# Sixteen graphs through four GNN layers on one core: the edge chain of the last layer handed on tile by tile instead of graph by graph

## The chip, the cores and the metric

The program runs on one core of a Trainium2 chip. Five in-order engines work on it: TensorE (PE, with its weight loads PEld), VectorE (DVE), ScalarE (ACT), GpSimd (POOL) and the engine SP, which only issues DMAs. Each engine takes its instructions in the order in which they were written, and a wait on a semaphore holds everything behind it on that engine. The metric is the device time of one execution in microseconds. Before the change the median of three runs is 955.64 (953.63 to 957.01).

## The reference, cut to what matters

Input are 16 graphs `x` of 512 nodes with 128 features and one 512 x 512 matrix `adj`. Four layers follow each other, each wrapped as `x = layernorm(x + layer(x))`.

```
L0  gated graph recurrence, 5 steps: m = adj h;  z, r = sigmoid(...);  h = (1-z) h + z tanh(...)
L1  attention: softmax over masked leaky_relu(e_src[i] + e_dst[j]), then elu(attn h)
L2  Chebyshev: y = x W0 + adj x W1 + adj^2 x W2 + ...
L3  e = (x a_i)[i] + (x a_j)[j];  e = (e - mean) rsqrt(var) * adj + adj
    e = leaky(e);  alpha = softmax(e, axis=1);  x4 = layernorm(x + sigmoid(alpha x))
```

The change is in L3. There the softmax runs over the first index, so that with the matrix held transposed (`edge[j]`, j a tile of 128 columns) the maximum and the sum of a column lie along the free axis of one partition. Each of the four tiles j needs its own maximum, shift, exponentials, sum and reciprocal; the product with `x` then sums over all four.

## The kernel before, in words

The kernel has two parts. The first runs the recurrence L0 for all graphs in loops of four graphs. The second, from about 548 us, sends the graphs one after another through L1, L2 and L3. For this second part every engine has a table of stages (`ticks`, line 249): an opening, a steady tick that is repeated for seven values of t (5 to 11) with lags, so that `(weigh, 5)` at tick t means graph t-5, and a closing that lists the rest. The tables fix the order of instructions on each engine; the engines are tied together by semaphores alone. In a steady tick one graph leaves and one enters, and several are under way at different stages.

The stages that the text below names, for graph b: on PE `once`, `weigh` and `twice` (L609, 32 records) are the Chebyshev products, `pair_means` (L621), `pair_row` (L628) and `pair_sums` (L635) the means, the spread row and the variance of L3, `gather` (L643, 32 records) its last product; `prob_turns`, `attend` (L563), `project` belong to L1. On DVE `row_stats`, `row_means`, `row_spread` are the layernorm statistics, `normalise(b, 2)` (L1062) makes the nodes `x3N`, `pair_terms` (L1288) the eight dot products with a_i and a_j, `edge_scores(b, j)` (L1308) the scaled scores of tile j with the column maximum, `column_minima` (L1315) and `column_shifts` (L1320) the shift -max or -0.2 max, `leaky(b, j)` (L1325), `column_inverse` (L1330) the reciprocals. On ACT `normed` (L835) feeds the scores, `edge_exp(b, j)` (L843) takes the exponentials with the sum, `shares(b)` (L849) scales the nodes by the reciprocals into `yN`, `sigmoid` (L856), `normalise(b, 3)` (L761) the final layernorm. On POOL `root` (L1474) and `pair_root` take powers -0.5, and `x2_low(b)` (L1485) subtracts a 128 x 512 tile.

Before, the chain goes by graph: `column_minima` waits for all four score tiles, `column_inverse` for all four sums, `shares` makes four instructions behind one wait and signals once, and `gather` waits once and then runs 16 products, output tile by output tile. SP stores each graph with one DMA of 256 KB after the final layernorm on ACT.

Of the kernel before, what the change touches and what calls it, by code (L numbers as in the profile page):

```python
# [15 lines left out]
ALU = mybir.AluOpType  # L16
# [37 lines left out]
def build(nc, x_nat, x_tr, adj_nat, adj_tr, keep_pack, temp_pack, out):  # L54
# [7 lines left out]
    with ExitStack() as ctx:  # L62
# [117 lines left out]
        x1_done = norm_done[0]  # L180
        (maxima_ready, row_shift_ready, x1_turned, x1_copied, projection_ready, projection_copied, near_ready,
# [127 lines left out]
        def edges(b):  # L309
            return last_edge if b == B - 1 else usual_edge  # L310
# [17 lines left out]
        def _(sp):  # L328
# [28 lines left out]
            with sp.Fori(0, B, 1) as b:  # L357
                store(b)
            sp.wait_ge(stored, 16 * B)
# [3 lines left out]
        def _(pe):  # L363
# [273 lines left out]

            def gather(b):
                own = edges(b)
                wait(pe, shares_ready, b + 1)  # L640
                for i in range(NT):
                    for j in range(NT):
                        last = mm(own.pairs[:, i * D:(i + 1) * D], own.edge[j][:, i * P:(i + 1) * P], own.yN[:, j, :],  # L643
                                  start=(j == 0), stop=(j == NT - 1))
                last.then_inc(gathered_ready, 1)
# [5 lines left out]
                   (attend, 1, 0), (attend, 1, 1), (attend, 1, 2), (attend, 1, 3), (x2_turn, 0)),  # L651
                  ((pair_means, 6), (once, 5), (pair_sums, 6), (prob_turns, 3), (pair_row, 6),
                   (x1_turn, 2), (prob_turn_2, 3), (prob_turn_3, 3), (weigh, 5), (project, 2),
                   (attend, 3, 0), (near_row, 2), (twice, 5), (attend, 3, 1), (attend, 3, 2), (gather, 6),
                   (attend, 3, 3), (x2_turn, 4), (adj_square, 6)),
                  ((adj_square, 6), (pair_means, 6), (once, 7), (adj_square, 7), (adj_square, 8),
                   (pair_sums, 6), (adj_square, 9), (prob_turns, 9), (pair_row, 6), (x1_turn, 10),
                   (prob_turn_2, 9), (prob_turn_3, 9), (adj_square, 10), (adj_square, 11), (weigh, 7),
                   (project, 10), (adj_square, 12), (attend, 9, 0), (near_row, 10), (twice, 7),
                   (attend, 9, 1), (attend, 9, 2), (gather, 6), (attend, 9, 3), (pair_means, 7),  # L660
                   (pair_row, 7), (x2_turn, 8), (pair_sums, 7), (once, 8), (prob_turns, 10),
                   (prob_turn_2, 10), (x1_turn, 11), (weigh, 8), (prob_turn_3, 10), (project, 11),
                   (attend, 10, 0), (attend, 10, 1), (near_row, 11), (twice, 8), (attend, 10, 2),
                   (attend, 10, 3), (once, 9), (gather, 7), (prob_turns, 11), (prob_turn_2, 11),
                   (pair_means, 8), (x2_turn, 9), (x1_turn, 12), (prob_turn_3, 11), (pair_sums, 8),
                   (pair_row, 8), (project, 12), (attend, 11, 0), (near_row, 12), (weigh, 9),
                   (attend, 11, 1), (attend, 11, 2), (adj_square, 13), (twice, 9), (attend, 11, 3),
                   (once, 10), (gather, 8), (prob_turns, 12), (prob_turn_2, 12), (x2_turn, 10),
                   (x1_turn, 13), (pair_means, 9), (prob_turn_3, 12), (pair_row, 9), (project, 13),
                   (pair_sums, 9), (attend, 12, 0), (near_row, 13), (weigh, 10), (once, 11), (twice, 10),  # L670
                   (attend, 12, 1), (attend, 12, 2), (attend, 12, 3), (x1_turn, 14), (x2_turn, 11),
                   (gather, 9), (weigh, 11), (pair_means, 10), (prob_turns, 13), (pair_sums, 10),
                   (pair_row, 10), (prob_turn_2, 13), (project, 14), (prob_turn_3, 13), (twice, 11),
                   (near_row, 14), (once, 12), (attend, 13, 0), (attend, 13, 1), (attend, 13, 2),
                   (attend, 13, 3), (x1_turn, 15), (adj_square, 14), (gather, 10), (x2_turn, 12),
                   (pair_row, 11), (pair_means, 11), (prob_turns, 14), (pair_sums, 11), (prob_turn_2, 14),
                   (prob_turn_3, 14), (project, 15), (weigh, 12), (attend, 14, 0), (near_row, 15),
                   (attend, 14, 1), (attend, 14, 2), (attend, 14, 3), (twice, 12), (once, 13),
                   (gather, 11), (prob_turns, 15), (x2_turn, 13), (prob_turn_2, 15), (pair_means, 12),
                   (pair_row, 12), (prob_turn_3, 15), (pair_sums, 12), (weigh, 13), (attend, 15, 0),  # L680
                   (attend, 15, 1), (attend, 15, 2), (attend, 15, 3), (twice, 13), (once, 14),
                   (gather, 12), (adj_square, 15), (x2_turn, 14), (once, 15), (pair_means, 13),
                   (pair_row, 13), (x2_turn, 15), (pair_sums, 13), (weigh, 14), (weigh, 15), (twice, 14),
                   (twice, 15), (gather, 13), (pair_means, 14), (pair_row, 14), (pair_sums, 14),
                   (pair_means, 15), (pair_row, 15), (pair_sums, 15), (gather, 14), (gather, 15)))
# [3 lines left out]
        def _(act):  # L689
# [67 lines left out]
            def normalise(b, i):  # L757

                wait(act, centre_ready[i], b + 1)
# [85 lines left out]

            def shares(b):
                wait(act, column_inv_ready, b + 1)
# [5 lines left out]
            def sigmoid(b):  # L853
# [5 lines left out]
                   (line_exps, 0, 1), (line_exps, 0, 2), (line_exps, 0, 3), (x1_cols, 2),  # L859
                   (prob_cols, 0, 0), (prob_cols, 0, 1), (prob_cols, 0, 2), (prob_cols, 0, 3),  # L860
                   (line_exps, 1, 0), (adj2_rows, 0), (line_exps, 1, 1), (line_exps, 1, 2),
                   (line_exps, 1, 3), (elu_exp, 0), (projected, 2), (adj2_rows, 1), (prob_cols, 1, 0),
                   (prob_cols, 1, 1), (prob_cols, 1, 2), (prob_cols, 1, 3), (line_exps, 2, 0),
                   (x2_high, 0), (line_exps, 2, 1), (line_exps, 2, 2), (line_exps, 2, 3), (x2_cols, 0),
                   (u_cols, 0), (prob_cols, 2, 0), (prob_cols, 2, 1), (prob_cols, 2, 2), (adj2_rows, 2),
                   (prob_cols, 2, 3), (adj2_rows, 3), (adj2_rows, 4), (x1_cols, 3), (elu_exp, 1),
                   (g_rows, 0), (projected, 3)),
                  ((line_exps, 2, 0), (x2_high, 4), (line_exps, 2, 1), (sigmoid, 6), (line_exps, 2, 2),
                   (line_exps, 2, 3), (x2_cols, 4), (elu_exp, 3), (u_cols, 4), (prob_cols, 2, 0),
# [678 lines left out]
```

## Time and profile before

| what | value |
|---|---|
| median of three runs | 955.64 us |
| the profiled execution, its own time | 957.48 us |
| its span, first to last instruction | 955.7 us |
| granted TensorE clock, mean | 0.984 |
| PE busy | 913.8 us, 96% |
| DVE busy | 832.7 us, 87% |
| ACT busy | 670.9 us, 70% |
| POOL busy | 104.0 us, 11% |

The profiled execution lies 1.84 us above the median of the runs. How to read the views used below: the view of stretches gives, for each stretch, its length, the busy time of each engine with the count of instructions, and the granted clock (1.00 is 2.4 GHz, 0.50 is 1.2 GHz). The timeline gives start, duration, engine, line, operation, output and inputs; a count x32 merges a run of equal instructions, and a bracket at the end gives the idle time in front and what ended it.

### The profile page before, as it was taken

What the parts mean: (1) busy time and instruction counts of PE and PEld (TensorE: products, weight loads), DVE (VectorE), ACT (ScalarE), POOL (GpSimd) and SP (SyncE); (2) the same over time, 40 slices, a digit from 0 to 9 for tenths busy, and PEclk for the clock granted to TensorE, in tenths of its full rate; (3) what the DMA queues carried; (4) which work ended last, traced back from release to release, by engine and by line L of the source; (5) the groups of instructions that cost most, each with busy time, mean ns of one, the idle gap of its engine ahead of it and who ended that gap; (6) DMA issues with size and microseconds to landing.
All of it is one profiled execution on the core that took longest, in us unless ns stands there. A gap on an engine that the chain in (4) does not pass through costs nothing.

```text
span 955.7 us, 16235 instructions
## 1 busy us (share of the span) xinstructions
PE 913.8 (96%) x5230; PEld 787.1 (82%) x5230; DVE 832.7 (87%) x2480; ACT 670.9 (70%) x1241; POOL 104.0 (11%) x100
## 2 busy tenths in 40 slices
PE   8999999999999999999999989899999999999964
PEld 6888888888888888888888658799999999988864
DVE  5888889888888888888888887899999999899884
ACT  4666666666666666666666476788998888788656
POOL 0000000000000000000000011122222222221311
PEclk9999999999999999999999999999999999999986
DMA  9000001000010000010000000000000000000000
GB/s 342 15 1 0 0 11 34 1 0 0 0 34 11 0 0 0 11 33 1 0 0 0 1 1 1 1 13 12 12 13 12 13 12 12 12 1 13 12 23 33
DMA packets 6822, 16.54 MB, mean 17 GB/s; under 512 B 752, under 2 KB 752, under 8 KB 6256
## 3 DMA queue, kind: packets, MB, share of 16 engines
q1 hardware_dynamic: 6768, 15.87, 4.6%
q8 instruction: 28, 0.46, 0.2%
q14 instruction: 26, 0.21, 0.1%
HBM read 11.67 MB, written 4.19 MB: 17 GB/s over the span
## 4 chain that ended last, share of the span: by engine, by line
PE 74%; DVE 16%; ACT 4%; issue 4%; POOL 1%; DMA 1%; SPq 0%; POOLq 0%; ACTq 0%; DVEq 0%
PE bank L375 8%; PE bank L378 8%; PE bank L376 8%; PE bank L423 6%; PE bank L425 6%; PE bank L424 6%; PE bank L383 4%; PE bank L609 4%; PE bank L368 4%; PE bank L370 4%; PE bank L369 4%; PE bank L643 2%; PE bank L595 2%; PE bank L597 2%; PE bank L539 2%
## 5 line engine op out<-in xcount | busy, mean ns | idle before, releaser
L1474 POOL TENSOR_TENSOR rstd<-var_eps,minus_half 128x4 f32<-128x4 f32 x64 | 73.3, 1147 | 742.6 <-DVE var_eps L1029 701.1
L375 PE MATMUL bank<-adjT_hi,hN 128*128 128x512 f32 x380 | 150.6, 396 | 0.2 <-issue 0.2
L376 PE MATMUL bank<-adjT_lo,hN 128*128 128x512 f32 x380 | 149.2, 393 | 0.0
L720 ACT ACTIVATE work<-bank,bias_r 128x512 f32<-128x512 f32 x80 | 55.2, 690 | 108.1 <-PE bank L425 108.1
L378 PE MATMUL bank<-adjT_hi,hN 128*128 128x512 f32 x380 | 102.7, 392 | 0.0
L691 ACT ACTIVATE mT_hi<-bank 128x512 fp32r<-128x512 f32 x80 | 47.9, 599 | 52.9 <-PE bank L378 52.9
L375 PEld LDWEIGHTS bank<-adjT_hi,hN 128*128 128x128 f32 x380 | 72.1, 190 | 15.1 <-issue 0.4
L378 PEld LDWEIGHTS bank<-adjT_hi,hN 128*128 128x128 f32 x380 | 71.9, 189 | 15.1
L376 PEld LDWEIGHTS bank<-adjT_lo,hN 128*128 128x128 f32 x380 | 72.1, 190 | 14.7
L1158 DVE TENSOR_TENSOR work<-work,state 128x512 f32<-128x512 f32 x80 | 55.4, 692 | 25.0 <-ACT work L729 24.9
L423 PE MATMUL bank<-mT_hi,w_hi 128*128 128x512 f32 x160 | 69.3, 433 | 0.0
L643 PE MATMUL bank<-yN,edge 128*128 128x128 f32 x480 | 58.9, 283 | 10.9 <-ACT yN L849 10.9
L926 DVE TENSOR_TENSOR hN<-bank,hN 128x512 fp32r<-128x512 f32 x64 | 44.2, 691 | 27.8 <-ACT hN L691 27.8
L643 PEld LDWEIGHTS bank<-yN,edge 128*128 128x128 f32 x480 | 57.3, 199 | 12.1 <-ACT yN L849 12.0
L691 ACT ACTIVATE parts<-work 128x512 fp32r<-128x512 f32 x80 | 50.6, 633 | 20.0 <-DVE work L1149 20.0
L425 PE MATMUL bank<-mT_lo,w_hi 128*128 128x512 f32 x160 | 62.9, 393 | 0.0
L926 DVE TENSOR_TENSOR parts<-work,parts 128x512 fp32r<-128x512 f32 x80 | 55.4, 692 | 8.6 <-ACT parts L691 0.9
L424 PE MATMUL bank<-mT_hi,w_lo 128*128 128x512 f32 x160 | 62.7, 392 | 0.0
L715 ACT ACTIVATE work<-bank,bias_z 128x512 f32<-128x512 f32 x80 | 55.2, 690 | 6.5 <-PE bank L425 2.7
L563 PE MATMUL bank<-gatN,work 128*128 128x128 f32 x480 | 59.5, 275 | 0.0
L1149 DVE SCALAR_TENSOR_TENSOR work<-work,state 128x512 f32<-128x512 f32 x80 | 55.3, 692 | 4.5 <-ACT work L720 2.1
L1162 DVE SCALAR_TENSOR_TENSOR work<-work 128x512 f32<-128x512 f32 x80 | 55.4, 692 | 2.7
(252 smaller groups left out, 2351.8 us busy)
## 6 DMA issues: line engine op xcount, KB each, us to landing
state<-x_tr SPq DMA_DIRECT2D x16, 256.0 KB, 2.7
out<-x_all SPq DMA_DIRECT2D x16, 256.0 KB, 2.0
x_all<-x_nat SPq DMA_DIRECT2D x3, 1024.0 KB, 14.4
x_all<-x_nat SPq DMA_DIRECT2D x4, 256.0 KB, 7.7
adjT<-adj_tr SPq DMA_DIRECT2D x4, 256.0 KB, 5.2
edge<-adj_nat SPq DMA_DIRECT2D x1, 1024.0 KB, 10.5
work<-temp_pack SPq DMA_DIRECT2D x1, 512.0 KB, 8.0
work<-temp_pack SPq DMA_DIRECT2D x1, 384.0 KB, 7.1
```

The source lines that it names most:

```text
L375: mm(psum, xN_hi[:, j, :], aT_hi[:, j, :], start=(j == 0), stop=False)
L376: mm(psum, xN_hi[:, j, :], aT_lo[:, j, :], start=False, stop=False)
L378: last = mm(psum, xN_lo[:, j, :], aT_hi[:, j, :], start=False, stop=(j == NT - 1))
L423: mm(psum, wt_hi, mv_hi, start=start, stop=False, skip_group_check=True)
L424: mm(psum, wt_lo, mv_hi, start=False, stop=False, skip_group_check=True)
L425: return mm(psum, wt_hi, mv_lo, start=False, stop=stop, skip_group_check=True)
L563: last = mm(line(b).out[:, i * D:(i + 1) * D], line(b).turned[j][:, i * P:(i + 1) * P], of_graph(gatN)[:, j, 0:D], start=(j == 0), stop=(j ...
L643: last = mm(own.pairs[:, i * D:(i + 1) * D], own.edge[j][:, i * P:(i + 1) * P], own.yN[:, j, :], start=(j == 0), stop=(j == NT - 1))
L691: return nc.scalar.activation(dst, src, ACT.Copy)
L926: return tt(dst, whole, hi.bitcast(F32), ALU.subtract)
L1158: tt(dh[:, slot.i], th[:, slot.i], hT[slot.s], ALU.subtract).then_inc(dh_ready, 1)
L1474: nc.gpsimd.tensor_tensor(rstd[i][:, :], var_eps[i][:, :], minus_half[:, :], ALU.pow).then_inc(rstd_ready[i], 1)
```

## The change

What is by graph before is by tile after, for every graph (`BY_TILE = 0`). `column_minima` becomes four `column_minimum_of(b, j)`, each on one column and waiting for its own score tile; `column_shifts` four `column_shift_of`; `column_inverse` four `column_inverse_of`. `edge_exp(b, j)` waits for the shift of its own tile, `share_of(b, j)` for its own reciprocal and signals itself, and `gather_of(b, j)` waits for one share and adds that tile's part to all four output tiles. Graph 15's final layernorm moves from ACT (with `centres` on DVE) to `last_rows` on DVE, which signals after each tile, and its store becomes two DMAs of 128 KB. All the tables of order are new.

```diff
+        BY_TILE = 0
+        def signals(b):
+            return min(b, BY_TILE) + max(0, b - BY_TILE) * NT
...
-            with sp.Fori(0, B, 1) as b:
+            with sp.Fori(0, B - 1, 1) as b:
                 store(b)
-            sp.wait_ge(stored, 16 * B)
+            half = NT // 2
+            for t in (0, half):
+                sp.wait_ge(last_tiles_done, t + half)
+                sp.dma_start(out[:, B - 1:B, t:t + half], x_all[:, B - 1:B, t:t + half]).then_inc(stored, 16)
+            sp.wait_ge(stored, 16 * (B + 1))
...
+            def gather_of(b, j):
...
+                own = edges(b)
+                wait(pe, shares_ready, signals(b) + j + 1)
+                for i in range(NT):
+                    last = mm(own.pairs[:, i * D:(i + 1) * D], own.edge[j][:, i * P:(i + 1) * P], own.yN[:, j, :],
+                              start=(i + j == 0), stop=(j == NT - 1), skip_group_check=True)
+                if j == NT - 1:
+                    last.then_inc(gathered_ready, 1)
...
             def edge_exp(b, j):
-                if j == 0:
-                    wait(act, column_shift_ready, b + 1)
+                if j == 0 or b >= BY_TILE:
+                    wait(act, column_shift_ready, signals(b) + j + 1)
...
+            def share_of(b, j):
...
+                wait(act, column_inv_ready, signals(b) + j + 1)
+                nc.scalar.activation(edges(b).yN[:, j, :], of_graph(x3N)[:, j, :], ACT.Copy,
+                                     scale=edges(b).col_inv[:, j:j + 1]).then_inc(shares_ready, 1)
...
+            def last_rows(b):
+                if b < B - 1:
+                    return
+                wait(dve, rstd_ready[3], b + 1)
+                for t in range(NT):
+                    ts(one(b)[:, t, :], edges(b).x4pre[:, t, :], moments[3][:, t, 0:1], rstd[3][:, t:t + 1],
+                       ALU.subtract, ALU.mult).then_inc(last_tiles_done, 1)
...
+            def column_minimum_of(b, j):
...
+                wait(dve, edge_scores_ready, b * NT + j + 1)
+                at = slice(j, j + 1)
+                ts(edges(b).col_neg[:, at], edges(b).col_max[:, at], -1.0, None, ALU.mult).then_inc(minima_ready, 1)
+            def column_shift_of(b, j):
...
+                wait(dve, minima_ready, signals(b) + j + 1)
+                at = slice(j, j + 1)
+                stt(edges(b).col_shift[:, at], edges(b).col_max[:, at], -SLOPE, edges(b).col_neg[:, at], ALU.mult,
+                        ALU.min).then_inc(column_shift_ready, 1)
+            def column_inverse_of(b, j):
...
+                wait(dve, edge_exps_ready, b * NT + j + 1)
+                at = slice(j, j + 1)
+                nc.vector.reciprocal(edges(b).col_inv[:, at], edges(b).col_sum[:, at]).then_inc(column_inv_ready, 1)
...
-                   (attend, 3, 0), (near_row, 2), (twice, 5), (attend, 3, 1), (attend, 3, 2), (gather, 6),
+                   (twice, 5), (attend, 3, 1), (attend, 3, 2), (gather_of, 6, 0), (gather_of, 6, 1),
```

The first place is DVE in a steady tick, from the last score tile of a graph to the next graph's attention scores (`state<-bank,mask`); `edge` is the score matrix. Before:

```order
L1308 ISA edge,col_max_a<-scaled,adjT 128x512 [waits normed_ready]
L1308 ISA col_max_a 128x1
L1325 SCALAR_TENSOR_TENSOR edge<-edge 128x512 [waits edge_scores_ready]
L1315 TENSOR_SCALAR col_neg_a<-col_max_a 128x4 [waits edge_scores_ready]
L1019 BN_AGGR moments<-stats 128x2 [waits norm_chain1]
L1019 BN_AGGR moments<-stats 128x2 x3
L1320 SCALAR_TENSOR_TENSOR col_shift_a<-col_max_a,col_neg_a 128x4 [waits minima_ready]
L1325 SCALAR_TENSOR_TENSOR edge<-edge 128x512 [waits edge_scores_ready]
L1226 RECIPROCAL row_inv_a<-row_sum_a 128x4 [waits probs_ready]
L1325 SCALAR_TENSOR_TENSOR edge<-edge 128x512 [waits edge_scores_ready] x2
L1190 ISA state,row_max_a<-bank,mask 128x512 [waits near_ready]
```

The same place after, from behind the third score tile on:

```order
L1083 TENSOR_SCALAR var_eps<-moments 128x4 [waits norm_chain1]
L1383 TENSOR_SCALAR col_neg_a<-col_max_a 128x1 [waits edge_scores_ready]
L1391 SCALAR_TENSOR_TENSOR col_shift_a<-col_max_a,col_neg_a 128x1 [waits minima_ready]
L1373 ISA edge,col_max_a<-scaled,adjT 128x512 [waits normed_ready]
L1373 ISA col_max_a 128x1
L1419 SCALAR_TENSOR_TENSOR edge<-edge 128x512 [waits edge_scores_ready] x2
L1383 TENSOR_SCALAR col_neg_a<-col_max_a 128x1 [waits edge_scores_ready]
L1419 SCALAR_TENSOR_TENSOR edge<-edge 128x512 [waits edge_scores_ready]
L1110 SCALAR_TENSOR_TENSOR centre<-moments,rstd 128x4 [waits rstd_ready3]
L1419 SCALAR_TENSOR_TENSOR edge<-edge 128x512 [waits edge_scores_ready]
L1391 SCALAR_TENSOR_TENSOR col_shift_a<-col_max_a,col_neg_a 128x1 [waits minima_ready]
L1400 RECIPROCAL col_inv_a<-col_sum_a 128x1 [waits edge_exps_ready]
```

The minimum and the shift now stand between the score tiles, for two of the four tiles directly behind each other; the fourth shift and the first reciprocal come behind the last leaky tile.

The second place is DVE in the same tick, from the Chebyshev statistics of one graph (`stats<-bank`) to its `x2N` rows. Before:

```order
L1330 RECIPROCAL col_inv_a<-col_sum_a 128x4 [waits edge_exps_ready]
L1198 TENSOR_TENSOR s_max_a<-gatN,row_max_a 128x4 [waits projection_copied,scores_ready]
L1204 SCALAR_TENSOR_TENSOR shift_a<-s_max_a 128x4 [waits maxima_ready]
L1029 TENSOR_SCALAR var_eps<-moments 128x4 [waits norm_chain1]
L1211 TENSOR_TENSOR bias_a<-gatN,shift_a 128x4 [waits row_shift_ready]
L1212 SCALAR_TENSOR_TENSOR bias_s_a<-gatN,shift_a 128x4
L1010 BN_STATS stats<-bank 128x6 [waits y_ready,norm_done2]
L1010 BN_STATS stats<-bank 128x6 x3
L1019 BN_AGGR moments<-stats 128x2 [waits norm_chain2]
L1019 BN_AGGR moments<-stats 128x2 x3
L1027 TENSOR_SCALAR var_eps<-moments 128x4 [waits norm_chain2]
L1068 TENSOR_SCALAR x2N<-x2pre,moments,rstd 128x128 [waits x2_lo_ready,x2_turned,rstd_ready1]
```

After:

```order
L1064 BN_STATS stats<-bank 128x6 x3
L1400 RECIPROCAL col_inv_a<-col_sum_a 128x1 [waits edge_exps_ready]
L1263 TENSOR_TENSOR s_max_a<-gatN,row_max_a 128x4 [waits projection_copied,scores_ready]
L1073 BN_AGGR moments<-stats 128x2 [waits norm_chain2]
L1073 BN_AGGR moments<-stats 128x2 x3
L1400 RECIPROCAL col_inv_a<-col_sum_a 128x1 [waits edge_exps_ready]
L1269 SCALAR_TENSOR_TENSOR shift_a<-s_max_a 128x4 [waits maxima_ready]
L1400 RECIPROCAL col_inv_a<-col_sum_a 128x1 [waits edge_exps_ready]
L1081 TENSOR_SCALAR var_eps<-moments 128x4 [waits norm_chain2]
L1276 TENSOR_TENSOR bias_a<-gatN,shift_a 128x4 [waits row_shift_ready]
L1277 SCALAR_TENSOR_TENSOR bias_s_a<-gatN,shift_a 128x4
L1133 TENSOR_SCALAR x2N<-x2pre,moments,rstd 128x128 [waits x2_lo_ready,x2_turned,rstd_ready1]
```

Three reciprocals and the attention shifts have moved from ahead of the statistics to between the statistics and `x2N`.

The third place is ACT in the same tick, from the edge exponentials to the attention exponentials (`work<-state`). Before:

```order
L843 ACTIVATE edge,col_sum_a<-edge,col_shift_a 128x512 [waits leaky_ready,column_shift_ready]
L843 ACTIVATE edge,col_sum_a<-edge,col_shift_a 128x512 [waits leaky_ready] x3
L761 ACTIVATE x_all<-x4pre,centre,rstd 128x128 [waits centre_ready3]
L761 ACTIVATE x_all<-x4pre,centre,rstd 128x128 x3
L849 ACTIVATE yN<-work,col_inv_a 128x128 [waits column_inv_ready]
L849 ACTIVATE yN<-work,col_inv_a 128x128 x3
L784 ACTIVATE work<-state,bias_a 128x512 [waits shifts_ready]
```

After:

```order
L879 ACTIVATE edge,col_sum_a<-edge,col_shift_a 128x512 [waits leaky_ready,column_shift_ready]
L887 ACTIVATE yN<-work,col_inv_a 128x128 [waits column_inv_ready]
L879 ACTIVATE edge,col_sum_a<-edge,col_shift_a 128x512 [waits leaky_ready,column_shift_ready]
L797 ACTIVATE x_all<-x4pre,centre,rstd 128x128 [waits centre_ready3]
L797 ACTIVATE x_all<-x4pre,centre,rstd 128x128 x3
L879 ACTIVATE edge,col_sum_a<-edge,col_shift_a 128x512 [waits leaky_ready,column_shift_ready] x2
L887 ACTIVATE yN<-work,col_inv_a 128x128 [waits column_inv_ready] x3
L820 ACTIVATE work<-state,bias_a 128x512 [waits shifts_ready]
```

The first share stands between the first and the second exponential, and the final layernorm of the older graph has moved in front of the third.

## Rows read from the trace of the kernel before

**Rows 1.** Stretches: length, busy (count) PE, PEld, DVE, ACT, POOL; clock, DMA share, GB/s.

```profile
615.63:747.67 132.04, 131.72 (x1011) 125.42 (x1009) 129.57 (x584) 117.94 (x250) 32.24 (x30) 1.00 0.03 11
747.67:891.10 143.43, 138.07 (x1051) 129.35 (x1050) 134.48 (x579) 118.70 (x252) 34.97 (x31) 1.00 0.03 11
891.10:956.00 64.90, 42.09 (x281) 38.50 (x279) 44.21 (x218) 39.08 (x93) 12.83 (x13) 0.81 0.07 25
```

**Rows 2.** Timeline of PE, one steady tick: start, duration, line, output and inputs.

```profile
637.63 3.74 PE L609 MATMUL bank<-gN,adj2T 128*128 128x128 f32 x32
...
659.63 3.74 PE L609 MATMUL bank<-gN,adj2T 128*128 128x128 f32 x32
...
669.90 0.29 PE L621 MATMUL bank<-pq_cols_a,mean_of 128*128 128x8 f32 x2
```

**Rows 3.** Timeline of DVE in the same tick.

```profile
662.69 0.16 DVE L1198 TENSOR_TENSOR s_max_a<-gatN,row_max_a 128x4 f32<-128x4 f32 x1
662.89 0.16 DVE L1204 SCALAR_TENSOR_TENSOR shift_a<-s_max_a 128x4 f32<-128x4 f32 x1
662.97 0.16 DVE L1029 TENSOR_SCALAR var_eps<-moments 128x4 f32<-128x4 f32 x1
...
663.48 0.89 DVE L1010 BATCH_NORM_STATS2 stats<-bank 128x6 f32<-128x128 f32 x4 [0.16 <-PE bank L609]
...
667.36 0.86 DVE L1288 CUSTOM_DVE_ANT_0 product<-work,a_i_row 128x128 f32<-128x128 f32 x1
...
668.15 0.28 DVE L1288 CUSTOM_DVE_ANT_0 product<-work,a_i_row 128x128 f32<-128x128 f32 x1
```

**Rows 4.** Timeline of POOL and DVE, around two instructions of L1485.

```profile
666.79 1.28 POOL L1485 TENSOR_TENSOR hN<-x2N,hN 128x512 fp32r<-128x512 f32 x1 [0.65 <-ACT hN L691]
...
868.05 1.27 POOL L1485 TENSOR_TENSOR hN<-x2N,hN 128x512 fp32r<-128x512 f32 x1 [8.01 <-ACT hN L691]
...
868.14 1.20 DVE L1198 TENSOR_TENSOR s_max_a<-gatN,row_max_a 128x4 f32<-128x4 f32 x1
```

**Rows 5.** Timeline of ACT in a steady tick.

```profile
661.80 1.64 ACT L761 ACTIVATE x_all<-x4pre,centre,rstd 128x128 f32<-128x128 f32 x4
663.34 1.27 ACT L849 ACTIVATE yN<-work,col_inv_a 128x128 f32<-128x128 f32 x4
664.50 0.71 ACT L784 ACTIVATE work<-state,bias_a 128x512 f32<-128x512 f32 x1
...
680.97 0.72 ACT L843 ACTIVATE edge<-edge,col_shift_a 128x512 f32<-128x512 f32 x1
```

**Rows 6.** Timeline from the Chebyshev product of graph 13 to the normalised rows of graph 14.

```profile
887.37 3.74 PE L609 MATMUL bank<-gN,adj2T 128*128 128x128 f32 x32
...
901.22 0.28 PE L621 MATMUL bank<-pq_cols_a,mean_of 128*128 128x8 f32 x2
...
907.93 0.69 DVE L1325 SCALAR_TENSOR_TENSOR edge<-edge 128x512 f32<-128x512 f32 x1
...
909.51 1.89 DVE L1325 SCALAR_TENSOR_TENSOR edge<-edge 128x512 f32<-128x512 f32 x3
...
913.39 0.89 DVE L1010 BATCH_NORM_STATS2 stats<-bank 128x6 f32<-128x128 f32 x4
...
914.98 1.01 POOL L1474 TENSOR_TENSOR rstd<-var_eps,minus_half 128x4 f32<-128x4 f32 x1 [1.10 <-DVE var_eps L1027]
916.02 0.76 DVE L1062 TENSOR_TENSOR work<-bank,rstd 128x256 f32<-128x256 f32 x2 [1.12 <-POOL rstd L1474]
```

**Rows 7.** Timeline of the last gathers and of the end.

```profile
936.41 6.32 PE L643 MATMUL bank<-yN,edge 128*128 128x128 f32 x32 [9.46 <-ACT yN L849]
...
942.57 3.74 PE L643 MATMUL bank<-work,state 128*128 128x128 f32 x32
...
948.69 0.87 DVE L1010 BATCH_NORM_STATS2 stats<-spare_x4pre 128x6 f32<-128x128 f32 x4 [1.02 <-ACT x_all L761]
...
951.50 1.65 ACT L761 ACTIVATE x_all<-spare_x4pre,centre,rstd 128x128 f32<-128x128 f32 x4 [2.84 <-DVE centre L1045]
```

More of the change, by code:

```diff
@@ L656, in _ @@
[L656 to L685, printed above, removed]
@@ new lines, in _ @@
+                   (attend, 1, 0), (attend, 1, 1), (attend, 1, 2), (attend, 1, 3), (x2_turn, 0), (once, 0),
+                   (prob_turns, 2), (prob_turn_2, 2), (x1_turn, 3), (weigh, 0)),
+                  ((adj_square, 6), (prob_turn_3, 3), (project, 2), (attend, 3, 0), (near_row, 2),
+                   (twice, 5), (attend, 3, 1), (attend, 3, 2), (gather_of, 6, 0), (gather_of, 6, 1),
+                   (gather_of, 6, 2), (gather_of, 6, 3), (x2_turn, 4), (attend, 3, 3), (pair_means, 5),
+                   (once, 4), (pair_sums, 5), (prob_turns, 2), (prob_turn_2, 2), (x1_turn, 1),
+                   (pair_row, 5), (weigh, 4)),
@@ L757, in normalise @@
             def normalise(b, i):
+                if b == B - 1:
+                    return
                 wait(act, centre_ready[i], b + 1)
@@ L1057, in normalise @@
                     wait(dve, x4pre_ready, b)
[L1058 removed]
+                    wait(dve, shares_ready, signals(b - 1))
                 if i == 2:
@@ L1317, in column_shifts @@
             def column_shifts(b):
+                if b >= BY_TILE:
+                    return
                 wait(dve, minima_ready, b + 1)
@@ L1328, in column_inverse @@
             def column_inverse(b):
+                if b >= BY_TILE:
+                    return
                 wait(dve, edge_exps_ready, b * NT + NT)
@@ new lines, in _ @@
+                   (probabilities, 0, 1), (last_group, 0, 4), (last_group, 1, 1), (last_group, 1, 4),
+                   (probabilities, 0, 2), (probabilities, 0, 3), (scores, 1), (row_maxima, 1),
+                   (row_shifts, 1), (shifts, 1), (last_group, 0, 5), (probabilities, 1, 0),
+                   (probabilities, 1, 1), (row_inverse, 0), (scaled_rows, 0), (probabilities, 1, 2),
+                   (elu_relu, 0), (elu_residual, 0), (row_stats, 0, 1), (probabilities, 1, 3),
+                   (row_means, 0, 1), (row_spread, 0, 1), (scores, 2), (row_maxima, 2), (row_shifts, 2),
@@ new lines, in _ @@
+                   (shifts, 2), (row_inverse, 1), (normalise, 0, 1), (probabilities, 2, 0),
+                   (probabilities, 2, 1), (probabilities, 2, 2), (last_group, 1, 0), (probabilities, 2, 3),
+                   (row_inverse, 2), (last_group, 0, 6), (last_group, 2, 1), (scaled_rows, 1),
+                   (last_group, 1, 2), (elu_relu, 1), (elu_residual, 1), (last_group, 1, 3),
+                   (row_stats, 1, 1), (row_means, 1, 1), (row_spread, 1, 1), (last_group, 1, 5),
+                   (last_group, 2, 0), (last_group, 2, 2), (scores, 3), (last_group, 2, 4)),
```

485 lines of the change are left out of this document (286 added, 199 removed).

## The prediction

> **What bounds the kernel now.** I read the stretches first, to see which engine fills which part, then the timelines of one steady tick on PE, DVE, POOL and ACT, then the last 65 us. The first part, up to 548 us, is not touched by the change. The first of the seven steady ticks still fills up; in the six others (615.63 to 747.67) PE is busy 131.72 of 132.04 us, and DVE 129.57 [rows 1]: PE sets the pace, and DVE lies only 2% below it. The tick is 22.00 us long, from one `twice` to the next (637.63 to 659.63) [rows 2]. In the closing (747.67 to 891.10) PE is still busy 138.07 of 143.43 us, DVE 134.48; in the last stretch neither fills the time (PE 42.09, DVE 44.21 of 64.9), the clock falls to 0.81 on average, and the order of dependent work sets the end [rows 1].
>
> So there are two questions: what the finer hand-over saves in the last 65 us, and what it costs DVE in the ticks before, where DVE has next to no room.
>
> **The change in the steady ticks.** Per graph three DVE instructions become twelve: nine more. A small instruction that does not depend on the one in front of it occupies DVE for 0.08 us (662.89 to 662.97), one that does for 0.20 (662.69 to 662.89) [rows 3]. One column costs what four do: 512 columns take 0.69 us in `leaky` [rows 6], so three columns are some 4 ns. Nine at 0.08 are 0.72 us. In two of four tiles minimum and shift stand directly behind each other, 0.12 more each: 0.24. Against that, reciprocals now fill dependent gaps, that of the attention shift (0.12) and three or four like it around the statistics: about 0.5 back. Net +0.4 us per graph; the bounds are 0.2 (all gaps filled) and 0.96 (none).
>
> The Trainium skill bears on this place (Perfetto Trace Analysis, Optimizing Scalar/DVE Operations): each DVE operation on SBUF carries about 60 ns of access overhead, so grouping helps where the engine is saturated, while breaking up instructions helps where it is not and others wait for it. By its figure the nine cost 0.54 us, an estimate, against 0.72 by the rows. Its second half speaks for the change in the last 65 us, its first half against it in the ticks.
>
> A second term is POOL's `x2_low`. While it runs (666.79, 1.28 us), the first dot product of `pair_terms` takes 0.86 us in place of 0.28 and ends just as POOL does [rows 3, 4]; even a four-column instruction (868.14) is held for 1.20 us behind it [rows 4]. All six full ticks show that 0.58 us hold. `x2_low` follows `x2N` by way of a copy on ACT. Before, ACT starts the two attention exponentials at 664.50 and is through when `x2N` is [rows 5]. After, the attention shifts stand directly in front of `x2N`, so that the exponentials (0.71 each, a little less from start to start) run beside it and the copy comes 0.3 to 0.7 us later. `x2_low` then falls wholly onto `pair_terms`: the hold goes from 0.58 towards its 1.28. Bounds: -0.58 (it slips off) and +0.7; I take +0.3.
>
> The third term is ACT's new place in the loop. `share_of(b, 0)` stands behind the first exponential and waits until DVE has done the last leaky tile and the reciprocal; only then follow exponential (0.7), final layernorm (1.54, from 661.80 to 663.34) and two exponentials (1.4) [rows 5]: with the share 4.0 us until DVE may take the fourth reciprocal, behind which its statistics chain is queued. DVE has 3.9 us of work in between (four attention scores, statistics). Bounds 0 and 0.4; I take 0.2.
>
> DVE's room is what it idles: 0.16 shown in front of the statistics, with rounding 0.2 us of the 22.00 [rows 3]. So the tick grows by 0.4 + 0.3 + 0.2 - 0.2 = 0.7 us and DVE becomes its bound. The loop through PE says the same: from the end of `twice` (663.3) to `pair_means` (669.90) [rows 2] pass 6.6 us, which PE fills exactly with `attend`, `gather` and turns, while DVE goes from the statistics to the end of `pair_terms`, just in time. What is put into that DVE stretch (three reciprocals, the attention shifts, the longer hold) comes out at `pair_means` at once. Six ticks: 6 x 0.7 = +4.2 us. From the bounds: 0, when the order hides everything, to 1.9 a tick or 11.
>
> **The closing.** PE idles 143.43 - 138.07 = 5.4 us here [rows 1], all that a finer hand-over can return. DVE's +0.4 for six graphs is 2.4, of which some fits into its 9 us of idle time. The bounds are -5.4 and +2.7; nothing tells them apart, and I take 0.
>
> **The last 65 us.** Gains, per chain: `gather` begins with the first share, so that behind the last only a quarter of it is left: of 3.6 us at full clock 2.7 fall away. The round through the reciprocal (0.45) is hidden for three tiles. At the very end graph 15's statistics waited 1.02 us for ACT's layernorm of graph 14, which now is long done, and four DVE instructions of about 0.26 replace `centres` and 1.65 us on ACT, 0.75 less [rows 7]. The store is two halves, of which the second is issued as late as the whole would be; I count it at nothing.
>
> Against them stands the new order. Before, graphs 14 and 15 went through the edge chain together; after, 14 is a full chain ahead. From one `pair_means` to the next I add up: 6.7 us to the first leaky tile (901.22 to 907.93), 2.5 for the leaky tiles, 0.9 statistics, 0.7 until POOL starts, 1.0 POOL, 0.8 `normalise` [rows 6], 1.8 `pair_terms` (eight at 0.28 less their overlap): 14.4 us. Between them stand the shift pairs, reciprocals and neighbours' statistics, and one `normalise` of graph 15: 1.1 to 3.1 us, an estimate. So 17.5 from 13 to 14 and 15.5 from 14 to 15. From there to the end of the last `gather`: 6.7 again, 0.7 for its shift pairs and 1.3 for the half clock, 0.6 leaky, four exponentials with shares at 1.0 and three rounds through DVE at 0.5, 2.0 for a quarter of a gather at half clock with its latency (6.32 / 4 = 1.6) [rows 7]: 16.8. Then 7.7 to the end, before 9.4 (946.3 to 955.7). `pair_means` 13 came 10.1 us after `twice` 13 (891.1 to 901.22); `once` 15 and a turn leave that stretch (3.3) and half of `attend` 15 enters it (1.8), both estimates: 8.6. The sum from the end of `twice` 13 is 66.1, less the 1.8 of `attend`, which before ran ahead of `twice` 13: 64.3, against 955.7 - 891.1 = 64.6 [rows 6]. So the longer queue takes the gains back: -0.3 us. The bounds are -4.9 (all four gains, no cost) and +4 (another 2 us for each of the two periods).
>
> **Sum.** 957.48 + 4.2 + 0 - 0.3 = 961.4 us for the profiled execution; it lies 1.84 above the median of the runs shown, so 959.5 for the median.
>
> **The rivals.**
> - *The tick stays at 22.00.* For it: POOL's hold depends on where `x2_low` falls, and 0.4 us would nearly fit. Against it: DVE's room is 0.2 us. Then only the tail is left: 955.3.
> - *Faster: the hand-over by tile takes over in the tail.* The place is the last graph: gather beside shares (2.7), reciprocal round (0.45), layernorm wait (1.0), DVE in place of ACT (0.75): 4.9 us, with the tick unchanged: 957.48 - 4.9 - 1.84 = 950.7. It decides if DVE is not late in the single chains of 14 and 15. For it: PE waited 9.46 us for the shares of graph 14 [rows 7]; against it: the single chain is counted at 15.5 to 17.5 us.
> - *The chain one behind another costs more.* The steady loss and another 4 us in the tail: 963.5. DVE's row of twelve small dependent steps would be drawn out by exactly what is in front of them.
>
> **How the numbers follow.** A measurement of this kernel tells about 0.3%, 2.9 us, from no change: below 952.8 is faster, above 958.5 slower. The forecast (DVE bounds the tick) has 0.44, its own range 956.5 to 963.5; the tick at 22.00 has 0.22; the faster rival 0.22; the drawn-out chain 0.12. Of the forecast's part 0.08 lies below 958.5. That makes slower 0.48, the same 0.30, faster 0.22. The extremes of all bounds are 945 and 974; the range that leaves two in ten out is 949.5 to 967.5.
>
> **What would show it.** Right: `twice` starts 22.4 to 23.2 us apart in the steady ticks, PE shows idle time in front of `pair_means`, the first dot product takes over 0.86 us, and ACT waits about 1 us in front of the first share. In the tail `pair_means` of 13, 14 and 15 lie 15 to 18 us apart. Wrong: starts of `twice` 22.0 apart kill the first term, and a last stretch from `twice` 13 under 60 us kills the third.

## The result, and the profile after

The changed kernel takes 962.84 us (median of five runs, 960.53 to 963.24), the kernel before 955.34 beside it (five runs, 953.63 to 957.01): 1.0069 of before, 95% interval 1.0052 to 1.0086. It is slower, by 5.0 to 8.2 us. The prediction had 959.5, with 949.5 to 967.5 around it, and slower as the likeliest of the three outcomes.

The profiled execution took 962.61 us, with a span of 960.8, 5.1 more than that of before. First the stretches of the changed kernel, cut at the same events as before; columns as in [rows 1].

```profile
615.65:752.42 136.77, 133.39 (x1011) 125.82 (x1009) 134.70 (x636) 119.60 (x250) 30.81 (x30) 1.00 0.03 11
752.42:896.08 143.66, 138.76 (x1036) 129.00 (x1035) 136.74 (x640) 119.76 (x256) 31.19 (x30) 0.99 0.03 12
896.08:960.80 64.72, 43.92 (x297) 39.10 (x295) 48.80 (x245) 37.47 (x86) 16.42 (x15) 0.90 0.06 21
```

The six full ticks hold 4.73 of the 5.1 us: 136.77 in place of 132.04, with DVE busy 134.70. The closing and the last stretch (64.72 us, before 64.6 to the end of the span) lie within 0.3 us of before, although DVE does 2.3 and 4.6 us more in them. The last stretch had the higher granted clock, 0.90 in place of 0.81 [rows 1], and is no shorter for it. Then the timelines of one tick: PE, POOL, DVE and ACT, each with start, duration, line, operation, output and inputs, and in brackets the idle time and what ended it.

```profile
661.03 3.74 PE L620 MATMUL bank<-gN,adj2T 128*128 128x128 f32 x32
672.07 0.39 PE L632 MATMUL bank<-pq_cols_a,mean_of 128*128 128x8 f32 x2 [0.62 <-DVE pq_cols_a L1353]
683.88 3.74 PE L620 MATMUL bank<-gN,adj2T 128*128 128x128 f32 x32
...
669.10 1.27 POOL L1620 TENSOR_TENSOR hN<-x2N,hN 128x512 fp32r<-128x512 f32 x1 [1.35 <-ACT hN L725]
...
666.09 0.13 DVE L1400 RECIPROCAL col_inv_a<-col_sum_a 128x1 f32<-128x1 f32 x1
666.14 0.14 DVE L1269 SCALAR_TENSOR_TENSOR shift_a<-s_max_a 128x4 f32<-128x4 f32 x1
666.43 0.16 DVE L1400 RECIPROCAL col_inv_a<-col_sum_a 128x1 f32<-128x1 f32 x1
...
669.15 1.37 DVE L1353 CUSTOM_DVE_ANT_0 product<-work,a_i_row 128x128 f32<-128x128 f32 x1
670.45 0.28 DVE L1353 CUSTOM_DVE_ANT_0 product<-work,a_i_row 128x128 f32<-128x128 f32 x1
...
662.34 0.40 ACT L887 ACTIVATE yN<-work,col_inv_a 128x128 f32<-128x128 f32 x1 [1.21 <-DVE col_inv_a L1400]
```

`twice` now starts every 22.85 us (661.03 to 683.88; the first of the six ticks has 22.53), and PE stands 0.62 us in front of `pair_means`, where it did not stand before [rows 2]. POOL's `x2_low` runs 669.10 to 670.37, and the first dot product, begun at 669.15, ends only behind it, at 670.52: 1.37 us, in place of 0.86 [rows 3]. The fourth reciprocal starts 0.29 us behind the instruction ahead of it. ACT waits 1.21 us in front of the first share. The tick, PE's wait, the dot product and ACT's wait stand in the prediction's list of what would show it.

The last stretch in the changed kernel, the rows that answer to [rows 6, 7]:

```profile
892.24 3.84 PE L620 MATMUL bank<-gN,adj2T 128*128 128x128 f32 x32
904.38 0.39 PE L632 MATMUL bank<-pq_cols_a,mean_of 128*128 128x8 f32 x2
922.40 0.28 PE L632 MATMUL bank<-pq_cols_a,mean_of 128*128 128x8 f32 x2
937.88 0.39 PE L632 MATMUL bank<-pq_cols_b,mean_of 128*128 128x8 f32 x2 [0.16 <-DVE pq_cols_b L1353]
947.84 5.67 PE L656 MATMUL bank<-work,state 128*128 128x128 f32 x32 [8.04 <-ACT work L887]
...
954.97 0.87 DVE L1064 BATCH_NORM_STATS2 stats<-spare_x4pre 128x6 f32<-128x128 f32 x4
957.58 1.11 DVE L1102 TENSOR_SCALAR x_all<-spare_x4pre,moments,rstd 128x128 f32<-128x128 f32 x4 [1.12 <-POOL rstd L1609]
```

The three `pair_means` of graphs 13, 14 and 15 lie 18.0 and 15.5 us apart: the edge chains run one behind the other. Behind the last one the finer hand-over does work: `gather` of 15 starts at 947.84, while ACT still makes exponentials (it takes 5.67 us, with waits for the shares and a mean granted clock of 0.66 in these 5.67 us), and the statistics of graph 15 no longer wait for ACT's layernorm.

### The profile page after: what moved, and what is told of

The parts are those of the page before. It is cut to its first block, busy times and chain, and to the rows that moved or that the text cites. A ratio compares the mean times of both kernels' runs of the same rounds, so it can differ in the third digit from the quotient of the medians.

```text
span 960.8 us, 16422 instructions
## 1 busy us (share of the span) xinstructions
PE 917.0 (95%) x5230; PEld 787.8 (82%) x5230; DVE 844.7 (88%) x2627; ACT 672.0 (70%) x1237; POOL 103.7 (11%) x100
## 4 chain that ended last, share of the span: by engine, by line
PE 66%; DVE 22%; ACT 5%; issue 4%; POOL 1%; DMA 1%; SPq 0%; POOLq 0%; DVEq 0%; ACTq 0%
PE bank L386 8%; PE bank L387 8%; PE bank L389 8%; PE bank L434 6%; PE bank L436 6%; PE bank L435 6%; PE bank L394 4%; PE bank L379 4%; PE bank L381 4%; PE bank L380 4%; DVE product L1353 3%; DVE edge L1373 3%; DVE edge L1419 2%; PE bank L620 2%; DVE stats L1064 2%
## 5 line engine op out<-in xcount | busy, mean ns | idle before, releaser
L1609 POOL TENSOR_TENSOR rstd<-var_eps,minus_half 128x4 f32<-128x4 f32 x64 | 71.1, 1117 | 735.7 <-DVE var_eps L1083 659.8
L620 PE MATMUL bank<-gN,adj2T 128*128 128x128 f32 x480 | 56.4, 276 | 1.5 <-ACT gN L725 1.4
```

The lines of the kernel that those rows point to most:

```text
L620: last = mm(psum, adj2T[:, j, t * P:(t + 1) * P], edges(b).gN[:, j, :], start=False, stop=(j == NT - 1), skip_group_check=True)
L1609: nc.gpsimd.tensor_tensor(rstd[i][:, :], var_eps[i][:, :], minus_half[:, :], ALU.pow).then_inc(rstd_ready[i], 1)
```

## Experiments

Beside the comparison of times, each verdict rests on the time from one `twice` to the next (the tick) and on the tail, here the time from the start of `twice` 13 to the end of the span: 68.3 us before (955.7 - 887.37), 68.6 after (960.8 - 892.24). The first part, which no kernel changes, differs by up to 2 us between profiled executions (the first `twice` starts at 590.2 to 592.4), so that ticks and tails tell more than spans.

**The hold alone taken away.** POOL's instruction in the changed kernel cut to a quarter, for graphs 1 to 7:

```diff
-                nc.gpsimd.tensor_tensor(own.x2_lo, own.x2N[:, :, :], own.x2_hi.bitcast(F32),
+                at = slice(0, 1) if 1 <= b <= 7 else slice(0, NT)
+                nc.gpsimd.tensor_tensor(own.x2_lo[:, at], own.x2N[:, at, :], own.x2_hi[:, at].bitcast(F32),
```

> The changed kernel, with x2_low of graphs 1 to 7 cut to one tile of four (128 x 128 in place of 128 x 512; three tiles of the low part keep older numbers). Theory A, that DVE's stretch from the end of twice to the end of pair_terms sets the tick and POOL's hold on the first dot product (1.37 us in place of 0.28) is the larger part of what it grew: the first dot product falls under 0.6 us, twice starts come 22.0 to 22.2 apart in place of 22.85, PE's idle time in front of pair_means (0.6 a tick) is gone, and the time falls by 4 to 5 us, to about 958. Theory B, that the twelve small instructions set it, and that what the hold gives back is waited away elsewhere (for the fourth reciprocal, or ACT): ticks stay over 22.6 and the time over 961.5.

Measured: 954.36 us, 0.9984 of before (0.9970 to 0.9998). POOL and DVE in one tick, and two `twice` starts:

```profile
663.80 0.46 POOL L1621 TENSOR_TENSOR hN<-x2N,hN 128x128 fp32r<-128x128 f32 x1 [1.34 <-ACT hN L725]
...
663.86 0.55 DVE L1353 CUSTOM_DVE_ANT_0 product<-work,a_i_row 128x128 f32<-128x128 f32 x1
...
655.75 3.74 PE L620 MATMUL bank<-gN,adj2T 128*128 128x128 f32 x32
677.76 3.74 PE L620 MATMUL bank<-gN,adj2T 128*128 128x128 f32 x32
```

The dot product falls from 1.37 to 0.55 and the tick from 22.85 to 22.0, nearly the same; PE no longer waits in front of `pair_means`. Theory A's price of the tick holds. All twelve small instructions are still there, and so is the wait for the fourth reciprocal, so theory B falls. The tick comes back to 22.0 all the same because the edit takes more of the hold away than had grown: 0.55 lies 0.31 below the 0.86 of before.

The time was missed: it fell by 8.5 us, not by 4 to 5. The six ticks hold 4.7 of it (132.04 in place of 136.77). Another 2.4 lie in the first of the seven ticks (21.53 in place of 23.91, at a granted clock of 1.00 in place of 0.93), 1.1 from the last of them to `twice` 13, and the first `twice` started 1.45 us sooner, within the spread named above. How much of these is the hold and how much the clock is not shown.

**DVE relieved at another place.** In the changed kernel, two leaky tiles of graphs 0 to 6 on half their columns:

```diff
-                stt(edges(b).edge[j], edges(b).edge[j], SLOPE, edges(b).edge[j], ALU.mult,
+                at = slice(0, 256) if b <= 6 and j < 2 else slice(0, 512)
+                stt(edges(b).edge[j][:, at], edges(b).edge[j][:, at], SLOPE, edges(b).edge[j][:, at], ALU.mult,
```

> The changed kernel, with leaky tiles 0 and 1 of graphs 0 to 6 on half of their columns (the other half is left as it is): DVE has about 0.6 us less per tick, outside the stretch from twice to pair_terms. Theory S, that DVE's whole work sets the tick wherever it lies: 22.85 falls to about 22.25 and the time to about 959.2. Theory A, that only the stretch behind the end of twice counts, since DVE waits there for PE (0.13 us a tick): starts stay at 22.8 or more, DVE idles 0.6 us longer in front of the Chebyshev statistics, and the time stays at 962.5 to 963.

Measured: 960.43 us, 1.0035 of before (1.0020 to 1.0049), ticks of 22.52. Both theories were half right. Groups of instructions in the six ticks (busy time and mean ns, then idle time in front and its end); the first line is the changed kernel's, the others are this run's, with DVE's fourth reciprocal:

```profile
L1064 DVE BATCH_NORM_STATS2 stats<-bank 128x6 f32<-128x128 f32 x24 | 5.3, 284 | 0.9 <-PE bank L620 0.2
...
L1064 DVE BATCH_NORM_STATS2 stats<-bank 128x6 f32<-128x128 f32 x24 | 5.3, 285 | 4.1 <-PE bank L620 4.1
L632 PE MATMUL bank<-pq_cols_a,mean_of 128*128 128x8 f32 x12 | 2.3, 266 | 1.8 <-DVE pq_cols_a L1353 1.8
...
664.77 0.14 DVE L1269 SCALAR_TENSOR_TENSOR shift_a<-s_max_a 128x4 f32<-128x4 f32 x1
664.83 0.15 DVE L1400 RECIPROCAL col_inv_a<-col_sum_a 128x1 f32<-128x1 f32 x1
```

In the changed kernel DVE waited only 0.2 us for `twice` in all six ticks: its whole work set the 22.85. Relieved, it comes down 0.33 a tick and then meets the second limit, the loop through PE: DVE now waits 0.68 a tick (4.1 / 6) for `twice`, and PE 0.3 (1.8 / 6) for `pair_terms`. From there on only the stretch between the two counts. The fourth reciprocal starts 0.06 us behind its neighbour, where the changed kernel had 0.29: its wait for the exponential was 0.23 us.

**The small instructions alone.** The order of before, with each by-graph stage of graphs 0 to 13 replaced by its four tile-wise ones in place, as `(column_inverse, 6)` by `(column_inverse_of, 6, 0)` to `(column_inverse_of, 6, 3)`.

> The kernel before in its own order, with minimum, shift, reciprocal, share and gather of graphs 0 to 13 each replaced by four in place, one tile and one signal each. If the nine small instructions cost what the prediction says (nine at 0.08 us, none in a dependent gap, less 0.2 of room), the tick grows from 22.00 to 22.4 to 22.6 and the time by 2.5 to 4.5 us over before. If what the tick grew by was the new order's alone (the hold, the place of the shifts), ticks stay at 22.0 to 22.1 and the time within 1 us of before.

Measured: 956.73 us, 0.9999 of before (0.9986 to 1.0012), ticks of 22.25 in five of six (DVE shows no wait, the first dot product takes 0.85 as before). The tick fell between the two expectations: nine instructions cost 0.25 us a tick and used up the wait of about 0.2 in front of the statistics, 0.45 in all. Over the ticks that is 1.2 us, too little for the comparison of times.

**The hold alone added.** The order of before, with one stage of ACT moved in the steady tick:

```diff
-                  ((line_exps, 2, 0), (x2_high, 4), (line_exps, 2, 1), (sigmoid, 6),
+                  ((line_exps, 2, 0), (line_exps, 2, 1), (x2_high, 4), (sigmoid, 6),
```

> The kernel before, with one edit of order: in the steady tick ACT makes the copy for x2_low (x2_high) behind the second pair of attention exponentials in place of the first, about 1.2 us later. No instruction is added. Theory A, that a later x2_low holds the dot products for its whole length and DVE's room of 0.2 us does not cover it: a dot product of 1.2 to 1.4 us, ticks of 22.3 to 22.6, and 2 to 3.5 us over before. Theory B, that small instructions are the cost and the hold is not: ticks of 22.0, and the time within 1 us of before.

Measured: 959.50 us, 1.0032 of before (1.0017 to 1.0047). POOL, DVE and PE in one tick:

```profile
667.83 1.34 POOL L1485 TENSOR_TENSOR hN<-x2N,hN 128x512 fp32r<-128x512 f32 x1 [1.52 <-ACT hN L691]
...
667.75 0.29 DVE L1288 CUSTOM_DVE_ANT_0 product<-work,a_i_row 128x128 f32<-128x128 f32 x1
667.96 1.35 DVE L1288 CUSTOM_DVE_ANT_0 product<-work,a_i_row 128x128 f32<-128x128 f32 x1
...
670.44 0.39 PE L621 MATMUL bank<-pq_cols_a,mean_of 128*128 128x8 f32 x2 [0.21 <-DVE pq_cols_a L1288]
```

The product that was already under way when POOL started was not held; the next one was, for all of POOL's time. Not an instruction was added, and the hold's growth (1.35 - 0.86 = 0.49) comes out whole in the tick: 22.50 in all but the first. Theory A stands. DVE's wait in front of the statistics covered nothing of it: they start 0.30 us behind the instruction ahead of them (663.35 to 663.65), and before 0.32 (663.16 to 663.48).

**The hold taken away from the kernel before**, by the same edit as in the first experiment.

> The kernel before, with x2_low of graphs 1 to 7 cut to one tile of four (three tiles of the low part keep older numbers). If PE alone sets the tick of before, the hold on the first dot product (0.86 us) shrinks and nothing else moves: ticks stay at 22.00, DVE idles 0.3 to 0.6 us more in front of the Chebyshev statistics, the time stays within 1 us of before. If the hold is part of what sets it: ticks under 21.7 and 2 to 3 us off the time.

Measured: 954.41 us, 0.9977 of before (0.9963 to 0.9992), ticks of 21.80: between the two expectations, and an answer about PE. PE in the kernel before, from its variance product to the turns, behind DVE's last tile of probabilities (`state<-work`), and the same place here:

```profile
672.45 0.69 DVE L1221 SCALAR_TENSOR_TENSOR state<-work 128x512 f32<-128x512 f32 x1
672.87 0.28 PE L635 MATMUL bank<-pq_squares_a,mean_of 128*128 128x1 f32 x2
673.20 0.33 PE L539 MATMUL bank<-keep,state 128*128 128x128 f32 x1
```

```profile
670.73 0.69 DVE L1221 SCALAR_TENSOR_TENSOR state<-work 128x512 f32<-128x512 f32 x1
671.74 0.28 PE L635 MATMUL bank<-pq_squares_a,mean_of 128*128 128x1 f32 x2
671.87 0.31 PE L539 MATMUL bank<-keep,state 128*128 128x128 f32 x1
```

The turns of the attention rows start 0.33 us behind the variance product before, 0.13 without the hold; every other group of PE's instructions takes the same within 0.03. The 0.20 was a wait that no bracket shows, since matmul records overlap (those of `twice` last 0.275 us each, and 32 of them take 3.74): DVE's tile ended 0.06 us ahead of the turns before (673.14), and 0.45 ahead of them here (671.42). PE's own floor is 21.80 or less, not 22.00.

**By graph in the new order.** The changed kernel, with graphs 0 to 6 by graph, each stage where the fourth tile's stood.

> The changed kernel in its own order, with graphs 0 to 6 by graph again: one minimum, shift, reciprocal, group of shares and gather, each at the place where the fourth tile's stood; graphs 7 to 15 by tile. If the nine small instructions cost 0.3 us a tick in this order (the tick's growth of 0.85 and the room of 0.2, less 0.51 of hold and 0.22 of waiting for the fourth reciprocal), and the loop from twice through pair_terms stands right below, ticks come to 22.5 to 22.6, and the time falls by about 2 us against the changed kernel, to 960.5 to 961.5. If the small instructions are most of it: ticks of 22.2 or less and 958.5. If the hand-over by graph delays ACT's chain, the fourth reciprocal and the shares: ticks of 22.85 or more.

Measured: 970.35 us, 1.0142 of before (1.0115 to 1.0169), ticks of 23.65. The last possibility came: 23.65, where 22.85 or more was written. The waits of the six ticks (total, times, longest):

```profile
ACT edge L881 <- DVE col_shift_a L1418: 9.2, 6, 1.6
PE bank L668 <- ACT yN L897: 8.5, 6, 1.5
```

ACT waits 1.5 us a tick for the whole graph's shift, and PE 1.4 for the shares. In the new order the tiles are worth 0.8 us a tick; it is built for them. The cost of tiles and that of the order can therefore not be added up as if they were independent.

**The last graph by graph.** The changed kernel, with graph 15 alone by graph.

> The changed kernel in its own order, with graph 15 alone by graph again (one minimum, shift, reciprocal, group of shares and gather, each at the place of the fourth tile's). The prediction counted the finer hand-over behind the last reciprocal at 2.7 us for the gather and 0.45 for the reciprocals' round. If that holds, the stretch from pair_means 15 to the end, 22.9 us in the changed kernel, becomes 25.5 to 27, and the time 965.5 to 967. If the gather of the last graph is hidden anyway (its clock, or ACT's exponentials are what the end waits for): under 23.8 us and under 964.

Measured: 966.12 us, 1.0108 of before (1.0081 to 1.0136). `gather` of 15 begins behind the last share and takes 5.3 us:

```profile
936.52 0.39 PE L632 MATMUL bank<-pq_cols_b,mean_of 128*128 128x8 f32 x2 [0.16 <-DVE pq_cols_b L1357]
...
950.41 5.26 PE L668 MATMUL bank<-work,state 128*128 128x128 f32 x32 [11.96 <-ACT work L897]
```

From `pair_means` 15 to the end it is 26.5 us (963.0 - 936.52) in place of 22.9: the finer hand-over behind the last graph is worth 3.6, where the prediction had 2.7 + 0.45. The mean granted clock from there to the end is 0.69, in the changed kernel 0.73, so that a small part of the 3.6 may be the clock's.

**The end alone.** The order and stages of before; only graph 15's last layernorm on DVE, with two stores.

> The kernel before with the end alone changed: graph 15 normalised on DVE, two stores of 128 KB. The prediction counted 0.75 us for DVE in place of centres and ACT, and 1.02 for the statistics' wait on ACT's layernorm of graph 14; in this order that wait stands. So: 0.5 to 0.8 us less from the last root to the end, 954.6 to 955.0, not to be told from no change. If the two stores or their waits cost something: 955.5 to 956.5.

Measured: 954.40 us, 0.9982 of before (0.9969 to 0.9995).

```profile
947.38 0.87 DVE L1069 BATCH_NORM_STATS2 stats<-spare_x4pre 128x6 f32<-128x128 f32 x4 [1.02 <-ACT x_all L799]
949.99 1.11 DVE L1107 TENSOR_SCALAR x_all<-spare_x4pre,moments,rstd 128x128 f32<-128x128 f32 x4 [1.12 <-POOL rstd L1623]
```

From these statistics to the end 5.8 us (953.2 - 947.38), before 7.0 (955.7 - 948.69): 1.2 less, where 0.5 to 0.8 was expected: 0.75 up to the end of the normalised rows, and 0.45 behind it, with the smaller last store. The wait for ACT stands, as expected.

**A better tail for the kernel before.** Three versions hand on graphs 14 and 15 alone by tile, in the order of before, and end like the one above. The first puts the tile-wise stages in place.

> The kernel before in its own order, with graphs 14 and 15 alone by tile in place, and graph 15 normalised on DVE with two stores. If the hand-over helps where graphs 14 and 15 still go through the chain together: 1.75 us at the end (the wait for ACT's layernorm, DVE in place of ACT) and about 1 us because the gathers start with the first share: 952.5, or 0.997 of before. If the end hides it (the stores, or the half clock of the last gathers): within 1 us of before. If small steps on DVE draw out the pair of chains: slower, by up to 1 us.

Measured: 955.16 us, 0.9984 of before (0.9968 to 1.0000), tail 67.0, the same as with the end alone (67.05 in the run above): the tiles in place gave nothing. The second version interleaves them.

> The kernel before in its own order up to the scores of graph 14; graphs 14 and 15 alone by tile, now interleaved (the shift of a tile behind its score, a reciprocal and a share behind each exponential, the final layernorm of 13 ahead of the exponentials of 14), and graph 15 normalised on DVE. If the gathers' start is what the end waits for, and two graphs together keep the engines busier than one behind the other: the first product of gather 14 starts 2 us earlier against pair_means 15 than in place, and the time comes to 951 to 953, 0.996 to 0.998 of before. If the half clock of the last gathers or the interleaved small steps take that back: 954 to 955, as with the edits in place.

Measured: 957.07 us, 1.0013 of before (1.0000 to 1.0026), tail 68.7: the gain was lost. ACT shows where:

```profile
931.19 1.65 ACT L799 ACTIVATE x_all<-x4pre,centre,rstd 128x128 f32<-128x128 f32 x4 [2.25 <-DVE centre L1115]
932.74 0.70 ACT L881 ACTIVATE edge<-edge,col_shift_a 128x512 f32<-128x512 f32 x1
```

The layernorm of 13, moved ahead of the exponentials, waits 2.25 us for its `centre` and then works 1.6, and the first exponential of 14 stands behind it. The third version moves that one stage back, and `sigmoid` 14 forward; the two moves were not tried singly.

> As b_tail2 (the order of before up to the scores of graph 14, then 14 and 15 by tile, interleaved), with ACT's final layernorm of 13 behind the fourth share of 14 and the sigmoid of 14 behind the last exponential of 15. If b_tail2 lost its gain because ACT stood 2.25 us in front of that layernorm: exponential 14, 0 begins about 1 us after its leaky tile is there, the first product of gather 14 comes 2 to 3 us sooner after pair_means 15 than in b_tail2 (11.7 us there), and the time is 952.5 to 954.5, 0.997 to 0.9985 of before. If it lost it to the small steps between the tiles: 955.5 or more.

Measured: 953.73 us, 0.9983 of before (0.9968 to 0.9998), tail 66.3, the shortest of all. Gather of 14 begins 8.8 us behind `pair_means` 15 (922.93), 11.7 in the second version:

```profile
931.77 5.85 PE L656 MATMUL bank<-yN,edge 128*128 128x128 f32 x32 [6.59 <-ACT yN L889]
938.63 2.15 PE L656 MATMUL bank<-work,state 128*128 128x128 f32 x16 [1.01 <-ACT work L889]
```

It has a lower time than the kernel before, by 0.2 to 3 us, and than the changed one. Most of that is the end alone: `b_rows`, in which nothing goes by tile, comes as low in the comparison, and of the 2.0 us of tail it gives 1.3.

## Why the prediction was right, and by which steps

**Direction, place and mechanism were right, in part with luck in the sizes.** The loss was forecast in the steady ticks, through DVE, at 0.7 us a tick; it is 0.85 in five of the six and 0.53 in the first, 4.73 in place of 4.2. The rival of the unchanged tick and the faster one fall with the `twice` starts and a tail of 64.7 us from the end of `twice` 13. The drawn-out chain named 963.5, nearest to the measured time, but its mechanism (4 us more in the tail) did not come.

- **Nine small instructions, +0.4 net.** In the order of before they cost 0.45 (0.25 and the wait of 0.2 that they used up), less than the 0.72 that the prediction counted ahead of the gaps. In the new order about 0.3 is left for them, by difference: 0.85 + 0.2 - 0.51 - 0.23.
- **The hold, +0.3: mis-sized.** It grew by 0.51 (1.37 against 0.86). The prediction saw the copy on ACT come later, but took less than half of its upper bound of 0.7; the row in [rows 4] in which an instruction was held for 1.20 us was the better estimate, since `x2_low` now starts together with the dot products. With 0.51 in place of 0.3 the sum is 0.9 a tick.
- **The fourth reciprocal, +0.2:** 0.23, read from the two starts above.
- **DVE's room, 0.2: there, but not for every term.** The nine instructions in the order of before used it up (`b_tiles`); the later hold took nothing of it and came out whole (`b_late`). In the changed kernel DVE no longer waits, so that there its time is the tick and the subtraction holds. What did not hold is the sentence that PE sets the pace: PE's 131.72 busy of 132.04 [rows 1] contain 0.2 us a tick of waiting for DVE. Already before, a loop through both engines set the tick: DVE waits for `twice`, and PE's turns wait for DVE. This is why a longer hold in that stretch found no cover.
- **DVE becomes the bound, and the loop says the same:** both limits exist, but 0.33 us apart (22.85 and 22.52).
- **The closing, 0, and the tail, -0.3: near by luck.** The closing grew by 0.2 us and the tail by 0.1 (64.72 against 64.6 [rows 6]), by the cut at the end of `twice` 13. But half of `attend` 15 has changed sides (16 of its 32 records now follow `twice` 13, from 895.92 to 897.7), 1.8 us by the prediction's estimate. The prediction took these 1.8 off the tail to compare like with like, and nothing off the closing. Compared in this way, the closing is 2.0 us longer (forecast: 0) and the tail 1.7 shorter (forecast: 0.3); the two misses nearly cancel. In the tail the periods were near, 18.0 and 15.5 us between `pair_means` for 17.5 and 15.5, 8.3 from the end of `twice` 13 to the first of them (904.38 - 892.24 - 3.84) for 8.6; from the last one to the end it is 22.9, for 24.5. That the gains are real and the new order takes most of them back is shown by taking them singly: without tiles the last graph costs 3.6 us more in the changed kernel, the end alone gives the kernel before 1.3 us of tail (67.05 in place of 68.3), and yet the tail of the changed kernel, which has both, is shorter by 1.7 at most. The row of two chains one behind the other was not tried with everything else as before, so its own price is argued and not shown.

The prediction's difference against the profiled execution was 3.9 us, the spans differ by 5.1, and the medians by 7.5. The last 2.4 are not a step of the kernel: the profiled execution of before lies 2.1 us above its median, that of after 0.2 below. The interval of the comparison, 5.0 to 8.2 us, holds the 5.1.

**What stays open:** why the first full tick grows by only 0.53, how the 1.2 us at the end divide between the store and DVE beyond the 0.75, what makes the closing longer, and what gave `a_low` another 3.5 us in the first tick and in the closing; nothing was run on any of them.

## What to carry to other kernels

Before an edit adds work to an engine, find the engine's room in the rows, and look also for waits that no idle column shows: starts of pipelined matmuls that come later than in other places are such waits. An instruction of another engine that shares a resource has a price that depends on when it runs; an edit that moves its releaser by half a microsecond can cost more than the instructions it adds. Hand on by tile where an engine waits for the last quarter of something, which here was the end alone (3.6 us for the last graph in the new order, 0.75 for the last two in the order of before), and leave the saturated ticks as they were.

## What the runs showed of the hardware

While POOL ran a 128 x 512 subtraction of two SBUF operands, a DVE dot product of two SBUF operands ended only behind it (1.35 and 1.37 us in place of 0.28), and one under way at POOL's start ran on in 0.29. The Trainium skill (SBUF — State Buffer, SBUF: two separate sides) says that the port pair of the two is an exclusive lock, held for the whole instruction of whoever starts first; these rows agree. That the hold goes down with POOL's instruction alone (0.55 us for a quarter of it) agrees as well.

A small POOL instruction did not hold DVE, on the other hand: in the kernel before, `root` of 128 x 4 ran on POOL from 904.48 for 1.02 us, and an `edge_scores` with two SBUF operands, begun at 904.82, took its usual 0.69.

```profile
904.48 1.02 POOL L1474 TENSOR_TENSOR rstd<-var_eps,minus_half 128x4 f32<-128x4 f32 x1 [1.09 <-DVE var_eps L1029]
...
904.82 0.69 DVE L1308 CUSTOM_DVE_ANT_0 edge<-scaled,adjT 128x512 f32<-128x512 f32 x1 [0.42 <-ACT scaled L835]
```

Here the measurement decides: the time for which POOL shows as busy is not by itself the price of its work beside DVE. Whether the small size of this instruction or its operation, a power in place of a subtraction, spared DVE was not tried.
